# Attention and FFN block on one core: in the first batch, q projected beside k and v beside v

## The edit

In thin slots the second piece is q0 beside k1 (before: q0 beside v1), and the third and fourth are the two parts of v0 beside v1 (before: v0 beside k1). ScalarE evicts k1 (`full_qk`) between the exponentials of key tiles 6 and 7 and makes its high part behind those of tile 7; before, both stood behind the store of the context. DVE evicts v1 and then v0 behind the last maximum; before, v1 was evicted in mid-slot. The transposition waits for v1's eviction instead of k1's. All other slots keep their order.

```diff
--- before.py
+++ after.py
@@ -739,14 +739,16 @@
                 exps_ahead(s, 5)
                 split_next(s, 2)
                 exps_ahead(s, 6)
+                if s.thin:
+                    full_qk(s.i + 1, (s.p + 1) % PAIRS, 3)
                 exps_ahead(s, 7)
-                if not s.thin:
+                if s.thin:
+                    high_qk(s.i + 1, 1 - s.par, 3)
+                else:
                     split_next(s, 3)
                 exps_ahead(s, 8)
                 keep_context(s.i)
                 store_context(s.i, s.b, s.p)
-                if s.thin:
-                    split_next(s, 3)
                 if s.w:
                     high_w(s.i + 2)
                 if s.more:
@@ -999,7 +1001,7 @@
                     mix_high(o)
                 if s.post:
                     post_residual(n, other, x1[:, other, :])
-                if s.pre:
+                if s.pre and not s.thin:
                     in_v(s.i, V_ORDER[0])
                 inverse_ahead(s, 6)
                 max_ahead(s, 7, 0)
@@ -1021,6 +1023,8 @@
                 keep_low_context(s.i)
                 max_ahead(s, 9, 1)
                 if s.thin:
+                    dve.wait_ge(v_done, v_at(s.i, V_ORDER[1]))
+                    in_v(s.i, V_ORDER[0])
                     in_v(s.i, V_ORDER[1])
                 if s.xt:
                     in_split(s.i + 1)
@@ -1221,15 +1225,20 @@
             def second_side(s):
                 if s.qk:
                     pe.wait_ge(f_done, f_at(s.i + 1, 1))
-                    if s.pre:
+                    alone = s.thin or not s.pre
+                    if not alone:
                         pe.wait_ge(xn_other_dma, s.i * 32 + 32)
-                    project_pair(unit_qk(2, s.xt_now), own_v(1) if s.pre else unit_qk(3, s.xt_now))
+                    project_pair(unit_qk(2, s.xt_now), unit_qk(3, s.xt_now) if alone else own_v(1))
 
             def third_side(s):
-                if s.pre:
+                if s.thin:
+                    pe.wait_ge(f_done, f_at(s.i + 1, 3))
+                    pe.wait_ge(xn_other_dma, s.i * 32 + 32)
+                    project_pair(own_v(0), own_v(1), FIRST_STEPS)
+                elif s.pre:
                     pe.wait_ge(f_done, f_at(s.i + 1, 2))
                     pe.wait_ge(xn_step, xn_at(s.i, "v1"))
-                    project_pair(own_v(0), unit_qk(3, s.xt_now), FIRST_STEPS if s.thin else range(6 * DC))
+                    project_pair(own_v(0), unit_qk(3, s.xt_now))
                 else:
                     if s.qk:
                         pe.wait_ge(f_done, f_at(s.i + 1, 2))
@@ -1239,9 +1248,12 @@
 
             def fourth_side(s):
                 if s.thin:
-                    project_pair(own_v(0), unit_qk(3, s.xt_now), LAST_STEPS)
+                    project_pair(own_v(0), own_v(1), LAST_STEPS)
                 if s.xt:
-                    pe.wait_ge(f_done, f_at(s.i + 1, 3))
+                    if s.thin:
+                        pe.wait_ge(xn_step, xn_at(s.i, "v1"))
+                    else:
+                        pe.wait_ge(f_done, f_at(s.i + 1, 3))
                     transpose_xn(s.i + 1)
                 if s.out and s.pre:
                     pe.wait_ge(xn_step, xn_at(s.i, "v0"))
```

## The program it belongs to

```python
# x: (8, 1024, 256); 16 heads of 64; all float32
def attn(x):
    q = einsum('bsd,hpd->bhsp', x, q_w) + q_b      # k, v alike
    scores = einsum('bhqp,bhkp->bhqk', q, k) / sqrt(64)
    a = softmax(scores, axis=2)                    # over the queries
    ctx = einsum('bhqk,bhkp->bqhp', a, v)
    return ctx.reshape(B, S, H * 64) @ l_w.T + l_b
def ffn(x):                                        # token mix with the token before
    xr, xk = mu_r * x + (1 - mu_r) * x_prev, mu_k * x + (1 - mu_k) * x_prev
    return sigmoid(xr @ W_r) * (square(relu(xk @ W_k)) @ W_v)
x = x + layernorm(attn(layernorm(x)))
x = x + layernorm(ffn(layernorm(x)))
```

## Baseline

| | us |
|---|---|
| median of 3 runs | 2898.65 (2897.79 to 2898.69) |
| profiled execution, its own time | 2898.91 |
| its span in the profile | 2896.7 |
| PE / DVE / ACT / POOL busy | 2715.2 / 2133.4 / 1724.2 / 925.9 |

### One profiled run, no edit

How to read it: one execution, slowest core, us unless ns; L and a number is a source line. 1 busy time by engine, 2 the same in 40 slices (tenths; PEclk the granted TensorE clock), 3 DMA queues, 4 the chain that set the end, 5 groups by cost and what they waited for, 6 DMA issues and landing times.

```text
span 2896.7 us, 57544 instructions
## 1 busy us (share of the span) xinstructions
PE 2715.2 (94%) x18176; PEld 1703.9 (59%) x18176; DVE 2133.4 (74%) x3452; ACT 1724.2 (60%) x3022; POOL 925.9 (32%) x1470
## 2 busy tenths in 40 slices
PE   5888888999999999999999999999999999999965
PEld 4444445666666666666656666666666666555464
DVE  3554545788888878887788888888887887777766
ACT  2555555666666666666566666666666666666511
POOL 1222222333333333333333333333333333333222
PEclk8888889999999999999999999999999999999976
DMA  8334345545554555456545554555456544443231
GB/s 206 105 88 119 95 105 149 149 131 158 160 149 133 155 163 151 133 150 166 143 123 162 159 148 133 155 162 147 134 156 162 156 128 134 137 125 109 81 122 45
DMA packets 410877, 397.20 MB, mean 137 GB/s; under 512 B 38880, under 2 KB 366688, under 8 KB 410464
## 3 DMA queue, kind: packets, MB, share of 16 engines
q1 hardware_dynamic: 334816, 351.76, 44.7%
q10 hardware_dynamic: 75776, 41.95, 4.8%
HBM read 141.97 MB, written 109.05 MB: 87 GB/s over the span
## 4 chain that ended last, share of the span: by engine, by line
PE 85%; DVE 5%; issue 4%; DMA 3%; POOL 1%; ACT 1%; SPq 1%; DVEq 0%; POOLq 0%; ACTq 0%
PE context L1134 32%; PE score L1124 25%; PE side L1101 16%; PE side L1070 6%; PE context L1070 4%; DVE neg_max L829 2%; DMA v_pair<-v_scr 1%; DMA v_scr<-v_out 1%; DVE c_out L788 1%; PE side L1076 1%; DVE stats L794 0%; PE context L1150 0%; DVE mix L873 0%; DVE att L800 0%; DMA xt<-xt 0%
## 5 line engine op out<-in xcount | busy, mean ns | idle before, releaser
L645 ACT ACTIVATE e_ring<-score,neg_max 128x1024 f32<-128x1024 f32 x1024 | 1137.0, 1112 | 814.8 <-DVE neg_max L829 813.8
L829 DVE TENSOR_REDUCE neg_max<-score 128x1 f32<-128x1024 f32 x1024 | 1219.7, 1213 | 406.8 <-PE score L1124 406.1
L1134 PE MATMUL context<-e_ring,v_scaled 128*64 128x512 f32 x4096 | 955.6, 609 | 34.9 <-POOL v_scaled L516 34.8
L1124 PE MATMUL score<-q,k_own 64*128 64x512 f32 x3072 | 841.8, 406 | 37.4 <-ACT e_ring L645 32.4
L1124 PE MATMUL score<-q,k_moved 64*128 64x512 f32 x3072 | 840.8, 406 | 2.1 <-ACT e_ring L645 0.5
L1124 PEld LDWEIGHTS score<-q,k_own 64*128 64x128 f32 x3072 | 544.3, 186 | 298.6 <-ACT e_ring L645 205.7
L1134 PEld LDWEIGHTS context<-e_ring,v_scaled 128*64 128x64 f32 x4096 | 276.0, 138 | 583.0 <-issue 524.0
L1124 PEld LDWEIGHTS score<-q,k_moved 64*128 64x128 f32 x3072 | 544.2, 186 | 71.4 <-ACT e_ring L645 12.9
L1101 PE MATMUL side<-xt,w 64*128 64x512 f32 x3072 | 536.4, 389 | 8.6 <-issue 6.1
L516 POOL TENSOR_TENSOR v_scaled<-v_pair,e_inv 128x128 f32<-128x128 f32 x512 | 201.7, 400 | 1008.0 <-DVE e_inv L833 943.5
L1101 PEld LDWEIGHTS side<-xt,w 64*128 64x128 f32 x3072 | 416.8, 185 | 66.3 <-issue 6.5
(11 more groups left out here) (131 smaller groups left out, 3088.8 us busy)
## 6 DMA issues: line engine op xcount, KB each, us to landing
k_moved<-k_own SPq DMA_DIRECT2D x256, 256.0 KB, 3.7
w<-w SPq DMA_DIRECT2D x128, 320.0 KB, 5.9
v_pair<-v_scr SPq DMA_DIRECT2D x64, 512.0 KB, 5.1
c_scr<-c_out ACTq DMA_DIRECT2D x64, 512.0 KB, 5.8
c_low_scr<-c_out SPq DMA_DIRECT2D x64, 512.0 KB, 5.3
c_in<-c_scr SPq DMA_DIRECT2D x60, 512.0 KB, 3.9
c_in<-c_low_scr SPq DMA_DIRECT2D x60, 512.0 KB, 4.8
v_scr<-v_out SPq DMA_DIRECT2D x112, 256.0 KB, 2.3
```

The lines of the kernel that those rows point to most:

```text
L645: act.activation(e_ring[:, (2 * kt + h) % (2 * E_KEYS), :], score[h][:, :], ACT.Exp, bias=neg_max[:, kt % 2, h:h + 1], accum_out=e_sum[:, ...
L829: dve.reduce_max(neg_max[:, kt % 2, h:h + 1], score[h][:, :], AX.X, negate=True).then_inc(max_done, 1)
L1124: mm = pe.matmul(score[h][:, halves(c)], k[rows, kp, keys], q_tile(qp, par, c)[rows, :], start=term == 0, stop=term == 2)
L1134: mm = pe.matmul(context[head_rows(h), halves(c)], v_scaled[:, kt % E_KEYS, head_rows(h)], e_ring[:, (2 * kt + h) % (2 * E_KEYS), halves(c ...
```

## Expected

It took the first batch's eight turns to be bound by value eviction, store and v_pair load, not TensorE. 8 x 3.1 = 24.8 us on 2898.65 gave 2923.5, nudged up for the clock to 2924 us, range 2916 to 2932.

## Timing with the edit

Change in run time: +0.94%.

| | before | after |
|---|---|---|
| median, us | 2898.22 (2897.66 to 2898.69, 4 runs) | 2924.97 (2920.92 to 2930.82, 4 runs) |
| profiled execution / its span, us | 2898.91 / 2896.7 | 2930.82 / 2928.6 |
| PE busy, us | 2715.2 | 2722.2 |

The ratio is 1.0094 (95% interval 1.0076 to 1.0112): slower by 26.75 us of the medians, on a forecast of 2924 us. The profiled execution of after is the longest of its four, so sums taken from its trace come out some 6 us above the median.

What follows compares the result with a forecast made beforehand.

Steps and rivals of the forecast that it cites:

- The turn hangs on eviction, store and load: Slot's turn, first batch: TensorE waits for v_scaled behind eviction, store 2.29 and v_pair load 4.96; 28.8 us in 7 waits.
- One more link of 3.1 us: Turn: one v_out buffer makes v0's eviction wait for v1's store, adding 3.1 us from eviction start to next issue.
- Eight turns, 24.8 us: First batch's eight slots: 8 turns x 3.1 = 24.8 us on 2898.65, so 2923.5.
- A longer time at the lower clock, up to 0.5 us a turn: TensorE at the turn: longer standstill may keep it at its lower clock, up to 0.5 us a turn more.
- The scores are held back too, hidden in the same delay: DVE at the turn: split of xn behind v0's eviction holds scores back about 2.7 us, hidden within the 3.1 us delay.
- Nothing won from ScalarE: ScalarE at the turn: k's eviction moves into idle time, freeing 0.69 us at 213.66, without shortening store and load.
- The other side: Turn hangs on ScalarE's qk_f, k_own, w line: exps 2.6 us sooner, 8 x 2.6 = 21 us, 2878 us; faster 0.03.
- Nothing won in mid-slot: Mid-slot: taking v1's eviction out wins nothing, as TensorE leads the chain there.

Runs made afterwards that it cites:

- run 6: Not a run number: the text reads "a run 6 us above its median", meaning the profiled execution of the kernel after, 2930.82 us.

## Review

### Why the prediction was right

The measured outcome is 26.75 us slower (2898.22 to 2924.97 us; 2924 was forecast, 2916 to 2932 the range). The main cause: both halves of the values are now evicted at the end of the slot through one SBUF buffer, so the second eviction waits for the first store, and the next slot's v_pair load, which waits for both stores, is issued 6.36 us instead of 3.15 us behind the first eviction (means of seven turns). A kernel with a second buffer and everything else of the change was 10.1 us slower than before in place of 26.7.

- **The turn hangs on eviction, store and load.** It was said that TensorE stands there until the v_pair load has landed. Right: with the load issued ahead of the stores in seven of the eight slots, the kernel before dropped from 2900.27 to 2866.88 us, and TensorE's wait for v_scaled vanished from its trace.
- **One more link of 3.1 us.** The term was read off the trace of before, as the time from the last eviction to the next issue. It measured 3.21 us more a turn, of 3.75 in all. The new wait is plain in the trace of after: DVE is idle 2.47 us ahead of the second eviction, released by the store.
- **Eight turns, 24.8 us.** The count held, and the sum came within 2 us: 26.75 us by the medians. The trace has 3.75 us a turn; beside the 3.21 there are 0.31 us for a longer load and 0.23 us in all the rest of the slot. That trace is of a run 6 us above its median, and how the remaining 2 us of the medians divide between these two was not settled.
- **A longer time at the lower clock, up to 0.5 us a turn.** The term was given without a working. The traces go its way, but not in every pair. TensorE's busy time for the same 1638 matmuls of seven turns rose from 273.61 us before to 277.04 after, 0.49 a turn, with the granted clock at 0.89 and 0.87. With the load issued early it was 263.17 in the kernel before (clock 0.96) and 267.92 in the kernel after (0.92), 0.68 more a turn. With the second buffer, though, TensorE stood longer than before (8.6 us a turn in its waits around the turn against 7.1) and was busy for less, 269.91. Part of such a loss is hidden under the wait for the load: from the load's landing to the next eviction only 0.23 us came on top. The 16 context matmuls right behind that wait took 5.96 us in the mean of seven turns before and 6.18 after, but 5.0 to 6.7 in single turns (3.58 at clock 1.00, the upper level). So this size stays unsettled. What the load's landing added (0.31 us) was not in the sum.
- **The scores are held back too, hidden in the same delay.** The forecast was 2.7 us. In the traces the scores start 1.9 us behind the first eviction before and 4.6 us after (222.67 to 227.28), 2.7 more. That it is hidden was right: with the split of xn put between the evictions the scores came sooner, the wait for v_scaled rose from 4.7 to 7.7 us a turn, and the time was 2928.79 us. What the forecast did not see is that this second way costs nearly as much by itself: with the load taken off the turn in both kernels they still differed by 25.7 us, 3.2 a turn.
- **Nothing won from ScalarE.** The other side was that the turn hung on ScalarE's line of k1 and w ahead of the next exponentials, for 2.6 us a turn and 2878 us. The two times named for it, 213.66 and 215.54, are only 1.9 us apart, so the 2.6 does not follow from them. The exponentials did start 2.7 us sooner against the first eviction, and the time rose: ScalarE was not what ended the wait.
- **Nothing won in mid-slot.** From the load's landing to the next turn's first eviction it took 38.76 us before and 38.99 after.

The Trainium skill, DMA: Bandwidth & Descriptors, section Anatomy of one DMA — SWDGE (gpsimd) path, puts the fixed part of a DMA on that path at about 2.0 us and the moving at bytes / 436e9, which would be an estimated 2.6 us for a 256 KB store. These stores are issued from the sync queue, another path, and took 2.29 us, a little less. How much of the 2.29 us would stay with a smaller store no run here shows.

### What to carry to other kernels

Before work is moved next to its twin, look at the buffer through which both leave: two evictions that stood far apart in a slot could share one, and side by side they put a whole store (here 2.3 us) between them, in every engine's order that comes behind. A wait on an in-order engine delays everything queued after it, so follow each way from it to the critical engine: here the load and the split of xn carried nearly the same 3 us, and mending either alone left the difference between the two kernels as it was. And ask of a load at the end of a chain whether its data need the stores that it waits for; in seven of these slots they did not, and that was worth 33 us, more than the change cost.

### What the runs showed of the hardware

A 256 KB store from SBUF to DRAM landed after 2.29 to 2.31 us in all eight turns of the kernel before, where no other store of values stood right ahead of it. With the second buffer, where it was issued 0.6 us behind another of its size, it landed after 2.73 to 2.88 us, 0.5 to 0.6 us later in all turns but the first (0.4). Other copies follow it in the queue there (k_moved, 0.5 us behind), and how much of the delay is theirs was not tested. So the second of two such stores is not free, but far cheaper than waiting for the first: the link was 1.2 us longer than with one store, and 3.2 us longer with the wait.
